# A vision block with routed experts: one-comparison 0/1 matrices, an earlier second half of the last routing, reordered remainders, more fillers, masks over 64 rows

**Trace summary.** The page is one execution under the profiler, slowest core; times in us unless marked ns, Lnnn a source line. Parts: engine busy times, 40 slices in busy tenths (PEclk is TensorE's granted clock), DMA queues, the critical chain, the costliest instruction groups (busy, mean ns, idle before and its releaser), DMA issues.

```text
span 204.5 us, 4917 instructions
## 1 busy us (share of the span) xinstructions
PE 191.7 (94%) x1917; PEld 175.0 (86%) x1917; DVE 127.9 (63%) x392; ACT 92.2 (45%) x190; POOL 67.0 (33%) x106
## 2 busy tenths in 40 slices
PE   7988999999999998999999979997899999999991
PEld 2878898898898996989999765896899999999981
DVE  0267855866665045898897678656385485496373
ACT  2061640124464510384766817555666567553110
POOL 8541500003034000176676761620315315415000
PEclk9999999999999999999999996999999999999999
DMA  6999955007100000011011012293467678513533
GB/s 187 398 404 421 380 199 229 0 2 215 59 0 3 2 0 3 0 35 35 0 33 33 22 30 82 37 392 96 134 230 264 194 253 267 186 37 108 146 101 118
DMA packets 11814, 27.27 MB, mean 133 GB/s; under 512 B 3173, under 2 KB 7108, under 8 KB 10608
## 3 DMA queue, kind: packets, MB, share of 16 engines
q1 hardware_dynamic: 8976, 24.30, 34.8%
q0 software_dynamic: 2304, 2.21, 3.8%
q10 hardware_dynamic: 512, 0.46, 0.8%
HBM read 24.15 MB, written 5.77 MB: 146 GB/s over the span
## 4 chain that ended last, share of the span: by engine, by line
PE 62%; DMA 12%; DVE 9%; issue 5%; POOL 5%; ACT 3%; SPq 2%; POOLq 1%; DVEq 0%; ACTq 0%
PE ps L447 7%; PE ps L417 7%; PE ps L343 5%; PE ps L581 5%; DMA part<-parts 3%; DMA slots<-row,slot 3%; PE ps L437 3%; PE ps L424 2%; PE ps L397 2%; DMA xp<-patches 2%; PE ps L400 2%; PE ps L399 2%; PE ps L398 2%; PE ps L401 2%; POOL slots L902 2%
## 5 line engine op out<-in xcount | busy, mean ns | idle before, releaser
L932 POOL DMA_INDIRECT parts<-qT,toke x12 | 17.1, 1428 | 36.0 <-ACT qT L809 34.2
L902 POOL DMA_INDIRECT slots<-row,slot x16 | 16.4, 1024 | 34.5 <-issue 22.6
L1221 DVE TENSOR_TENSOR v<-v,ps 128x246 f32<-128x246 f32 x32 | 12.4, 406 | 15.9 <-ACT v L797 15.9
L1142 DVE TENSOR_TENSOR wqkv<-raw,wqkv 128x1024 fp32r<-128x1024 f32 x16 | 19.6, 1222 | 3.9 <-ACT wqkv L738 3.2
L581 PE MATMUL ps<-xp,v 128*123 128x192 f32 x128 | 22.0, 326 | 0.0
L581 PEld LDWEIGHTS ps<-xp,v 128*123 128x123 f32 x128 | 20.6, 186 | 0.0
L692 ACT ACTIVATE prob<-sm 128x588 f32<-128x588 f32 x8 | 5.7, 707 | 28.8 <-DVE sm L991 28.8
L562 PE MATMUL ps<-zeA,wqkv 128*128 128x246 f32 x64 | 18.6, 290 | 0.0
L566 PE MATMUL ps<-zeA,wqkv 128*128 128x246 f32 x64 | 18.0, 281 | 0.5 <-DVE zeR L1216 0.5
L797 ACT ACTIVATE v<-ps 128x246 f32<-128x246 f32 x32 | 11.9, 374 | 13.6 <-PE ps L568 13.5
L563 PE MATMUL ps<-zeA,wqkv 128*128 128x246 f32 x64 | 17.8, 278 | 0.0
(11 more groups left out here) (166 smaller groups left out, 489.5 us busy)
## 6 DMA issues: line engine op xcount, KB each, us to landing
raw<-w SPq DMA_DIRECT2D x8, 1025.0 KB, 6.2
xp<-w SPq DMA_DIRECT2D x8, 384.0 KB, 3.1
xp<-patches SPq DMA_DIRECT2D x8, 294.0 KB, 4.9
raw<-w_qkv SPq DMA_DIRECT2D x3, 768.0 KB, 6.0
slots<-blank SPq DMA_DIRECT2D x8, 196.0 KB, 4.3
xp<-slots SPq DMA_DIRECT2D x8, 196.0 KB, 4.7
parts<-zeros SPq DMA_DIRECT2D x1, 1176.0 KB, 7.7
part<-parts SPq DMA_DIRECT2D x4, 294.0 KB
```

The source lines that it names most:

```text
L902: P.indirect_dma_start(slots, bass.IndirectOffsetOnAxis(slot[:, p % PH, k:k + 1], 0), row[:, p % 2, k, :], None, bounds_check=EXPERTS * ST ...
L932: P.indirect_dma_start(parts, bass.IndirectOffsetOnAxis(toke[:, e, r:r + 1], 0), ye[0:EROWS, e % 2, r, :], None, bounds_check=TOPK * N + E ...
L1142: last = V.tensor_tensor(wsp[:, j, 1, half, :], raw13[j][:, half * W13:(half + 1) * W13], wsp[:, j, 0, half, :].bitcast(f32), ALU.subtract)
```

**Old kernel.**

- median of 3 runs: 206.77 us (206.45 to 208.6)
- profiled execution: 205.98 us, its span 204.5 us
- TensorE busy: 191.7 us (94%)
- VectorE, ScalarE, GpSimd busy: 127.9, 92.2, 67.0 us
- share of the chain that ended last: TensorE 62%, DMA 12%, VectorE 9%, GpSimd 5%
- an expert's slots (196 KB), issue to landing: 4.7 us, median of 8
- granted TensorE clock, 121 to 124 us: 0.75
- granted TensorE clock, 124 to 129.5 us: 0.83

**Reference program.**

```python
scores = jnp.where(causal, q @ k.T / sqrt(64), -100000.0)      # 49 x 49, per head and image
probs = softmax(xf @ gate_w.T);  top_p, top_i = top_k(probs, 2)
w = top_p / sum(top_p)
flat_e = top_i.reshape(-1)
pos = cumsum(one_hot(flat_e))[flat_e] - 1                      # place in the expert's buffer
keep = pos < cap;  didx = flat_e * cap + min(pos, cap - 1)
buf = zeros(E * cap + 1, D).at[where(keep, didx, E * cap)].set(x_rep)
z = 2 * buf * rsqrt(mean((2 * buf) ** 2) + eps) * norm_w
g, u = split(z @ w13.T);  y = buf + (silu(g) * u) @ w2.T
out = sum over the two choices of w * keep * y[didx]
```

**Change tried.**

- The mask product at the head of `scores` is one product over 128 rows for each of two banks, issued before each bank's scores. It becomes one product over 64 rows for each bank (rows 0 to 63 and rows 64 to 127), both before the scores; the matrix is the 64-row identity tiled 2 by 2.
- For pairs 6 and 7 a 0/1 matrix came from two passes (a comparison with the first choice's slot, then a comparison with the second added). It now comes from one comparison with one number per token and expert, `nearat`: the smaller of the two slots for expert 0, and the smaller of those at or above 256 for expert 1.
- VectorE works out slot numbers and row weights of both pairs in joint operations, right after the 0/1 matrices; ScalarE computes the ratios first, then `nearhi`, then `zlast`, then the rows. `nearlo` comes after the row weights.
- TensorE spreads `nearhi` of both pairs, then for each expert the stored rows and, last, the remainders.
- `keep_busy` gets two products twice more in step 8, and 3 and 9 in place of 2 and 7.

```diff
--- before.py
+++ after.py
@@ -403,13 +405,15 @@
             pe.wait_ge(sm_ready, p)
+        if p % PH == 0:
+            pe.wait_ge(q_ready, HP * (p // PH + 1))
+            pe.wait_ge(k_ready, HP * (p // PH) + 4)
+        for b in range(2):
+            r = slice(SLOT * b, SLOT * (b + 1))
+            mm(ps[:, b, 0:3 * PT], identb[r], causal[r], start=True, stop=False)
         for hp in range(HP):
             if p % PH == 0:
-                if hp == 0:
-                    pe.wait_ge(q_ready, HP * (p // PH + 1))
-                pe.wait_ge(k_ready, HP * (p // PH) + max(hp + 1, 3))
-            if hp % 3 == 0:
-                mm(ps[:, hp // 3, 0:3 * PT], identb, causal, start=True, stop=False)
+                pe.wait_ge(k_ready, HP * (p // PH) + max(hp + 1, 4))
             for i in range(2):
@@ -520,6 +524,8 @@
             logits(s - 2)
+        if s == PAIRS:
+            keep_busy(2, 3)
         if in_pairs(s + 1) and s != 1:
@@ -531,13 +537,14 @@
         if s == PAIRS:
+            keep_busy(2, 3)
             logits(PAIRS - 1)
         if PAIRS - 1 <= s < PAIRS + 2:
-            keep_busy((1, 2, 7)[s - PAIRS + 1], 3)
+            keep_busy((1, 3, 9)[s - PAIRS + 1], 3)
         if s == PH - 2:
@@ -582,10 +589,16 @@
-    def spread(part, p, e, begin):
-        for o, c in ((ps[:, e, 0:EC], slice(0, DA)), (ps[0:DR, e, EC:2 * EC], slice(DA, D))):
-            mm(o, part[:, p % 2, c], onehot[:, p % 2, e, :], start=begin and c.start == 0, stop=False)
+    def spread(part, p, e, begin=False, end=False):
+        q, c = ps[:, e, 0:EC], ps[0:DR, e, EC:2 * EC]
+        if begin:
+            mm(q, part[:, p % 2, 0:DA], onehot[:, p % 2, e, :], start=True, stop=False)
+        mm(c, part[:, p % 2, DA:D], onehot[:, p % 2, e, :], start=False, stop=False)
+        if not begin:
+            last = mm(q, part[:, p % 2, 0:DA], onehot[:, p % 2, e, :], start=False, stop=end)
+        if end:
+            last.then_inc(et_done, 1)
@@ -593,23 +606,23 @@
             mm(ps[0:DR, e, EC + c:EC + c + EROWS], xe[0:EROWS, e, r, DA:D], ident[0:EROWS, 0:EROWS], start=False, stop=False)
-            last = mm(ps[:, e, c:c + EROWS], xe[0:EROWS, e, r, 0:DA], ident[0:EROWS, 0:EROWS], start=False, stop=(r == 1))
-        last.then_inc(et_done, 1)
+            mm(ps[:, e, c:c + EROWS], xe[0:EROWS, e, r, 0:DA], ident[0:EROWS, 0:EROWS], start=False, stop=False)
+    def remainder_rows(e):
+        for p in (PAIRS - 2, PAIRS - 1):
+            spread(nearlo, p, e, end=(p == PAIRS - 1))
     pe.wait_ge(sm_ready, PAIRS)
-    pe.wait_ge(nearhi_ready, 1)
+    for p in (PAIRS - 2, PAIRS - 1):
+        pe.wait_ge(nearhi_ready, p - PAIRS + 3)
+        for e in range(NEAR):
+            pe.wait_ge(onehot_ready, NEAR * (p - PAIRS + 2) + e + 1)
+            spread(nearhi, p, e, begin=(p == PAIRS - 2))
     for e in range(NEAR):
-        pe.wait_ge(onehot_ready, e + 1)
-        spread(nearhi, PAIRS - 2, e, True)
-    pe.wait_ge(nearhi_ready, 2)
-    pe.wait_ge(nearlo_ready, 1)
-    for e in range(NEAR):
-        spread(nearlo, PAIRS - 2, e, False)
-    for e in range(NEAR):
-        pe.wait_ge(onehot_ready, NEAR + e + 1)
-        spread(nearhi, PAIRS - 1, e, False)
-        spread(nearlo, PAIRS - 1, e, False)
         stored_rows(e)
+        pe.wait_ge(nearlo_ready, 1)
+        remainder_rows(e)
@@ -713,12 +726,10 @@
-    def near_rows(p):
+    def near_rows(copy, p):
         act.wait_ge(scale2_ready, p + 1)
-        for copy in (zlast, nearhi):
-            last = A(copy[:, p % 2, :], h2[:, p % PH, :], ACT.Identity, scale=scale2[:, p % PH, 1:2], bias=shift2[:, p % PH, 1:2])
-        last.then_inc(nearhi_ready, 1)
+        return A(copy[:, p % 2, :], h2[:, p % PH, :], ACT.Identity, scale=scale2[:, p % PH, 1:2], bias=shift2[:, p % PH, 1:2])
@@ -778,9 +789,11 @@
     for p in (PAIRS - 2, PAIRS - 1):
-        near_rows(p)
+        weigh_second(p)
     for p in (PAIRS - 2, PAIRS - 1):
-        weigh_second(p)
+        near_rows(nearhi, p).then_inc(nearhi_ready, 1)
+    for p in (PAIRS - 2, PAIRS - 1):
+        near_rows(zlast, p).then_inc(zlast_ready, 1)
     for p in (PAIRS - 2, PAIRS - 1):
@@ -1109,32 +1122,42 @@
         u, w = PAIRS - 2, PAIRS - 1
+        q = slice(u % PH, u % PH + 2)
         pick(u)
         pick(w)
-        placed = [count_up(r) for r in (u, w)]
-        slotted = [settle(r, placed[r - u]) for r in (u, w)]
-        for r in (u, w):
-            dve.wait_ge(dve_seq, slotted[r - u])
-            mark(V.tensor_tensor(slotw[:, r % 2, :], slotf[:, r % 2, :], far[:, r % 2, :], ALU.add))
+        dve.wait_ge(before_read, PAIRS)
+        then(V.reduce_sum(place[:], picked[:], AX.X))
+        V.tensor_scalar(far[:], place[:], float(CAP), FAR, ALU.is_ge, ALU.mult)
+        then(V.tensor_tensor(slotf[:], first[:], place[:], ALU.add))
+        then(V.tensor_tensor(slotw[:], slotf[:], far[:], ALU.add))
+        low = mark(V.tensor_scalar(above[:], slotw[:], float(STRIDE), FAR, ALU.is_lt, ALU.mult))
+        nearest = mark(V.tensor_tensor(nearat[:, :, 0], slotw[:, :, 0], slotw[:, :, 1], ALU.min))
+        dve.wait_ge(dve_seq, low)
+        raised = mark(V.tensor_tensor(above[:], above[:], slotw[:], ALU.add))
         dve.wait_ge(ld_places, 16)
-        dve.wait_ge(dve_seq, n)
-        for r in (u, w):
-            for e in range(NEAR):
-                mark(V.tensor_scalar(onehot[:, r % 2, e, :], places_row[:, e, :], slotw[:, r % 2, 0:1], None, ALU.is_equal))
-            for e in range(NEAR):
-                dve.wait_ge(dve_seq, n - 1 + e)
-                V.scalar_tensor_tensor(onehot[:, r % 2, e, :], places_row[:, e, :], slotw[:, r % 2, 1:2], onehot[:, r % 2, e, :].bitcast(f32),
-                                       ALU.is_equal, ALU.add).then_inc(onehot_ready, 1)
-            if r == u:
-                dve.wait_ge(nearhi_ready, 2)
-                V.tensor_tensor(nearlo[:], zlast, nearhi[:].bitcast(f32), ALU.subtract).then_inc(nearlo_ready, 1)
-        filed = [file_rows(r, slotted[r - u]) for r in (u, w)]
-        total = [weighed(r) for r in (u, w)]
-        halves = [halve(r, total[r - u]) for r in (u, w)]
-        shared = [share_out(r, halves[r - u]) for r in (u, w)]
-        dve.wait_ge(dve_seq, filed[1])
-        for r in (u, w):
-            weigh_rows(r, shared[r - u])
+        dve.wait_ge(dve_seq, nearest)
+        def mark_place(r, e):
+            V.tensor_scalar(onehot[:, r % 2, e, :], places_row[:, e, :], nearat[:, r % 2, e:e + 1], None, ALU.is_equal).then_inc(onehot_ready, 1)
+        dve.wait_ge(dve_seq, raised)
+        second = mark(V.tensor_tensor(nearat[:, :, 1], above[:, :, 0], above[:, :, 1], ALU.min))
+        mark_place(u, 0)
+        dve.wait_ge(dve_seq, second)
+        mark_place(u, 1)
+        mark_place(w, 0)
+        mark_place(w, 1)
+        dve.wait_ge(ratio_ready, PAIRS)
+        total = mark(V.tensor_scalar(wsum[:], ratio[:], 1.0, None, ALU.add))
+        for a in range(2):
+            for k in range(TOPK):
+                dve.wait_ge(scattered[a][k], 16 * (u // 2))
+        V.tensor_tensor(slot[:, q, :], slotf[:], far[:], ALU.add)
+        dve.wait_ge(dve_seq, total)
+        then(V.reciprocal(share[:, :, 0], wsum[:]))
+        then(V.tensor_tensor(share[:, :, 1], ratio[:], share[:, :, 0], ALU.mult))
+        V.scalar_tensor_tensor(row[:, :, :, D], place[:], float(CAP), share[:], ALU.is_lt, ALU.mult).then_inc(slot_ready, 2)
+        dve.wait_ge(zlast_ready, 2)
+        V.tensor_tensor(nearlo[:], zlast, nearhi[:].bitcast(f32), ALU.subtract).then_inc(nearlo_ready, 1)
@@ -1332,7 +1355,7 @@
 "before": np.triu(np.ones((PT, PT), np.float32), 1).astype(mybir.dt.np(mybir.dt.bfloat16)),
-"masking": np.concatenate([np.eye(128), np.tile(causal, (1, 2 * 3))], axis=1).astype(mybir.dt.np(mybir.dt.bfloat16)),
+"masking": np.concatenate([np.tile(np.eye(SLOT), (2, 2)), np.tile(causal, (1, 2 * 3))], axis=1).astype(mybir.dt.np(mybir.dt.bfloat16)),
 "blank": blank,
```

More of the change, by code:

```diff
@@ L139, in vit_block @@
         slotw = sb("slotw", [PT, 2, TOPK])
+        above = sb("above", [PT, 2, TOPK])
+        nearat = sb("nearat", [PT, 2, NEAR])
         places_row = sb("places_row", [PT, NEAR, EC])
@@ L200, in vit_block @@
         sent = [[sem(f"sent{j}{r}") for r in range(2)] for j in range(2)]
-        ld_numbers, ld_places, ld_late, onehot_ready, nearhi_ready, nearlo_ready = (
-            sem(x) for x in ("ld_numbers", "ld_places", "ld_late", "onehot_ready", "nearhi_ready", "nearlo_ready"))
+        ld_numbers, ld_places, ld_late, onehot_ready, nearhi_ready, zlast_ready, nearlo_ready = (
+            sem(x) for x in ("ld_numbers", "ld_places", "ld_late", "onehot_ready", "nearhi_ready", "zlast_ready", "nearlo_ready"))
         ld_part = [[sem(f"ld_part{k}{b}") for b in range(PARTS)] for k in range(TOPK)]
```

**Outcome.** The edit saved 2.5% of the run time.

| | before | changed |
|---|---|---|
| median of 10 runs | 208.24 us | 203.14 us |
| profiled execution | 205.98 us | 201.18 us |
| its span | 204.5 us | 199.5 us |

The ratio of the changed kernel to the one before is 0.9753, 95% interval 0.9705 to 0.9801. Over ten runs, the first three among them, the old kernel's median is 208.24 us and not the 206.77 us of those three; the ratio is what counts. Ratios and their intervals leave out the runs that stand over 1.5% above the fastest of their kernel.

What follows compares the result with a forecast made beforehand. TensorE was taken to bound the kernel until about 115 us, then a second path of scatters and expert 2's load beside it. Masks 1.2 and scatters 1.0 off 206.8 gave 204.6 us, range 203.0 to 206.6.

Steps and rivals of the forecast that it cites:

- The masks: Attention's score blocks: one of two 0.23 us mask products vanishes in seven or eight blocks, 1.2 to 1.6 us, counted 1.2.
- the halves run at the same time: Score blocks: the two mask products, together on different halves of the rows, let one 0.23 us piece vanish.
- The mechanism of the scatters: Last routing: weights no longer end last, early loads hold scatters, which start 1.0 us sooner; TensorE's idle time loses 1.0.
- the early loads' landing: Last routing: both early slot loads land at about 127.3 to 127.7 us by the table's median, and GpSimd's scatters wait.
- bound by the same loads: Last routing: TensorE's stored rows, starting at 127.46 us, wait for the same early slot loads as the scatters.
- the spreading hardly ends sooner: Last routing: TensorE's spreading gains almost nothing, as the loads bind the stored rows and the remainders now follow them.
- The fillers: Last routing: nine instead of seven cost nothing if ended before the loads land; a better clock could add some tenths.
- The other side: Gate-up held back 1.0 us by remainders and fillers, scatters gaining nothing, masks still one after the other: 207.6 us.

**Why the prediction was right in direction and too small.**

It forecast 204.6 us from 206.8, or 1.1% less. Measured was 2.5% less (ratio 0.9753, interval 0.9705 to 0.9801; 203.14 against 208.24 us). That 203.14 us lies inside the stated range, 203.0 to 206.6 us, is luck: over ten runs the old kernel measured 1.5 us more than in the three that the forecast started from, and the ratio applied to 206.77 us gives 201.7 us, below the range. The main cause is two gains of about the same size, one behind the other: the mask products moved ahead of the scores (with them alone: ratio 0.9849, interval 0.9778 to 0.9921) and the sooner last routing (with everything but the masks: 0.9876, 0.9826 to 0.9925).

- **The masks were mis-sized, and the gain came from another place.** The prediction let one mask product's 0.23 us vanish from each score block, since the two products lie on different halves of the rows. Seven or eight times 0.23 us is 1.6 to 1.8 us, not the 1.2 to 1.6 us that it wrote, and it counted 1.2. The traces show 2.38 us between the first score block and the last routing, 2.17 of it in the eight blocks, which fell from 2.02 to 1.77 us each and by 0.36 us in the one that follows a wait. With both products ahead of the scores but over all 128 rows a block took 1.78 us; with 64-row products in the old places it took 2.12 us. It is the order that pays. A product over all 128 rows between products on 64 x 64 tiles costs the products around it as well: the 48 score products took 0.83 + 0.83 = 1.66 us split and 1.53 us together. The Trainium skill, "TensorEngine Tiling (Array Packing)", section Key Properties, says that "Changing tiling mode (not just tile) drains the TensorE"; by that rule a block with both 128-row products at its head changes mode once before its last score product, where the old block changed three times, and the traces agree (1.78 against 2.02 us).
- **That the halves run at the same time was right, and worth almost nothing.** The two 64-row products span 0.30 us together, two 128-row products 0.41 us. Yet the pair at the head of a block takes 0.23 us against 0.25 us, since behind the 128-row products ahead of the block even a single 64-row product takes 0.23 us, and a single 128-row one 0.12 us. The same section of the Trainium skill says that different tiles can execute in parallel, and the 0.30 us of the trace agree. Only in the block that follows a wait did the halves save more, 0.12 us (0.30 against 0.42 us).
- **The mechanism of the scatters was right, their size off.** The prediction had the row weights no longer end last, the early slot loads then hold the scatters, and TensorE's idle time ahead of expert 2 shrink. All three came so in the profiled execution, the loads ending last by only 0.3 us. The scatters started 3.99 us sooner, 2.53 of it carried over from attention and 1.46 from the routing itself, where 1.0 was forecast. The idle time fell from 1.53 to 0.28 us. That fall is no steady measure: with the old filler counts the changed kernel had the same ratio, 0.9753, and TensorE waited 1.8 us there. That the scatters set the end was tested: delayed by themselves by 3.1 us, they cost 1.5% (ratio 0.9904, interval 0.9864 to 0.9943, against 0.9753). The clock fell in most of those executions, but three with a mean clock of 0.999 to 1.00 had spans of 203.1 to 203.2 us, against 199.5 to 202.4 us without the delay.
- **The step that failed: the early loads' landing.** The prediction took the median of all eight slot loads, 4.7 us, and so had the early loads land at 127.3 to 127.7 us and TensorE's products on the stored rows "bound by the same loads" at 127.46 us. In the kernel before those two loads had landed by about 125.3 us: the median of the five slot loads between 115 and 150 us is 2.5 us, and between 125.0 and 125.5 us the DMA engines were almost idle (a busy share of 0.09). The stored rows were held by TensorE's own order, behind products that waited for VectorE's second passes. So "the spreading hardly ends sooner" was wrong as well: the first gate-up came 0.71 us sooner beyond what attention gave. In the changed kernel the loads are in use 2.5 us after their issue.
- **What kept the scatters from starting sooner still.** The early loads can be issued when pair 5's rows have landed. From the start of that pair's last scatter to the issue of the loads it took 2.4 us before (120.22 to 122.61) and 3.5 us in the changed kernel (117.69 to 121.21). Nothing was changed in it, and why it took 1.1 us longer stays open.
- **The fillers.** That they cost nothing was right, as far as the runs can tell. That they might help by the clock was not: with the old counts the changed kernel has the same ratio, 0.9753, and its profiled execution kept the full clock. The clock itself has a price: held near full by fillers in the old kernel's waits, it gave 0.4% (ratio 0.9961, interval 0.9931 to 0.9991); in the profiled execution TensorE then waited 2.0 us for expert 2's slots, 0.5 us more than before.
- **The other side** that was named with 207.6 us, a late gate-up, scatters that gain nothing and masks one after the other, did not come.

What stays open: how the 1.2% of the routing divides between one comparison in place of two, the joint operations and the remainders behind the stored rows. None of these was tried alone. The last 0.5 us of the profiled pair, one issue of a load in the old kernel's chain, may be chance.

**What to carry to other kernels.**

Count a product of another tile shape with what it does to its neighbours: compare whole blocks, not the entry of the product that goes. When two chains meet at one point (here TensorE's own work and scatter, load, transpose), a change pays in full only if it shortens both. Two products that run at the same time save only what the change to their tile shape does not take back. And take a transfer's landing from the same stage of the trace, by the first instruction that uses it, not from a median over stages with other traffic.

**What the runs showed of the hardware.**

- Mask products of 294 columns: one over 128 rows between two runs of 64 x 64 products adds 0.25 us to a block over having both in front (2.02 against 1.77); one over 64 rows in both places adds 0.35 us (2.12).
- Two mask products on different 64-row halves, writing different banks, ran at the same time: 0.30 us for the pair in TensorE's timeline, 0.41 us for two over 128 rows. Behind a 128-row product they took 0.23 us against 0.25 us until the scores began, behind a wait 0.30 against 0.42 us.
- The granted clock fell from 1.00 (2.4 GHz) to 0.50 (1.2 GHz) after stretches in which TensorE had been partly idle. With the masks alone it stayed at 0.50 until about 134.7 us, through the stored rows and into the first gate-up; in two other executions it followed a wait of 1.3 us for the early loads, and after a wait of 0.6 us in the changed kernel it did not fall. Across 24 of the 25 executions of the kernel before taken beside the mask runs, the longest left out, the mean clock went from 0.962 to 0.995, and the median was 0.977.
- A scatter's landing varied with no change to it: the time from the last indirect issue of pair 5 to the use of its completion was 3.44 us in the changed kernel's profile and 2.31 us in the one with the fillers taken back. It moved the issue of the early loads by 1 us, and the load behind it then took 2.53 and 3.67 us. So both landed at nearly the same time, 6.45 and 6.47 us after the issue began.
